# One-hots before the total: VectorE's order in the message loops of a graph network

## The diff under test

In each pair VectorE makes the one-hots of the pair two ahead before the total of the pair, not after it. No instruction is added or removed, and no wait is changed.

```diff
                     for n in range(PAIRS):
                         if n == 4:
                             tag(i, 1)
+                        hot(i, n + 2)
                         total(i, n)
-                        hot(i, n + 2)
                         if n < PAIRS - 1:
                             half_total(i, n + 1)
                         if n:
                             add(i, n - 1, blks)
```

## The computation

```python
edge_emb = _mlp(edge_features, ew1, eb1, ew2, eb2)
for w1, b1, w2, b2 in [(m0w1, m0b1, m0w2, m0b2), (m1w1, m1b1, m1w2, m1b2)]:
    h_src, h_dst = (node_emb[src], node_emb[dst])
    m_fwd = _mlp(jnp.concatenate([h_src, edge_emb, h_dst], axis=-1), w1, b1, w2, b2)
    m_bwd = _mlp(jnp.concatenate([h_dst, edge_emb, h_src], axis=-1), w1, b1, w2, b2)
    new_emb = node_emb + segment_sum(m_fwd, dst) + segment_sum(m_bwd, src)
    node_emb = _mlp(new_emb, aw1, ab1, aw2, ab2)
```

## Baseline

| what | value |
|---|---|
| median of 3 runs | 5302.28 us |
| the profiled execution, time / span | 5336.5 us / 5334.7 us |
| TensorE matmul busy | 3540.4 us (66%) |
| VectorE busy | 2637.6 us (49%) |
| GpSimd busy | 3141.2 us (59%) |
| ScalarE busy | 996.4 us (19%) |
| first layer's loop, 2068 to 2733 us: TensorE / VectorE / GpSimd busy | 530.71 / 480.24 / 382.56 us |
| its granted TensorE clock | 0.85 |
| second layer's loop, 3135 to 3801 us: TensorE / VectorE / GpSimd busy | 465.37 / 431.08 / 356.55 us |
| its granted TensorE clock | 0.81 |

### Profiler output for the unedited kernel

How to read it: one execution, slowest core, us unless ns; L and a number is a source line. 1 busy time by engine, 2 the same in 40 slices (tenths; PEclk the granted TensorE clock), 3 DMA queues, 4 the chain that set the end, 5 groups by cost and what they waited for, 6 DMA issues and landing times.

```text
span 5334.7 us, 79634 instructions
## 1 busy us (share of the span) xinstructions
PE 3540.4 (66%) x16960; PEld 2750.0 (52%) x16961; DVE 2637.6 (49%) x8890; ACT 996.4 (19%) x2388; POOL 3141.2 (59%) x3298
## 2 busy tenths in 40 slices
PE   6876648888844447778877777777689444334444
PEld 4665537777633335666656544444566333323333
DVE  6333346665243435777764366666442444454433
ACT  2321210000100003222226522222463000000001
POOL 1077777777177763555556455555551777657772
PEclk9998975555555558888888988888896555555555
DMA  4043432223211144666576566666762222411123
GB/s 112 5 128 132 133 109 52 53 53 50 27 52 52 52 47 110 155 154 155 152 139 174 138 157 155 155 153 155 140 161 87 53 52 53 43 49 52 52 53 31
DMA packets 471920, 511.49 MB, mean 96 GB/s; under 512 B 117733, under 2 KB 383134, under 8 KB 471727
## 3 DMA queue, kind: packets, MB, share of 16 engines
q0 software_dynamic: 138144, 348.28, 27.2%
q1 hardware_dynamic: 333712, 162.40, 12.6%
HBM read 368.30 MB, written 142.14 MB: 96 GB/s over the span
## 4 chain that ended last, share of the span: by engine, by line
PE 37%; issue 18%; POOL 17%; DMA 13%; DVE 8%; DVEq 3%; ACT 2%; POOLq 1%; SPq 0%; ACTq 0%
POOL arena L667 9%; PE psum L1684 8%; PE psum L1667 8%; POOL records L661 7%; PE psum L1677 3%; DMA arena<-table_x,gather_index_ring 3%; PE psum L1664 3%; DMA arena<-table_h,gather_index_ring 3%; PE psum L1701 3%; DMA arena<-table_y,gather_index_ring 3%; DMA arena<-backward_messages,run_of_lane 2%; DVE arena L1221 2%; PE psum L1642 2%; DVE arena L1158 2%; PE psum L1640 2%
## 5 line engine op out<-in xcount | busy, mean ns | idle before, releaser
L1667 PE MATMUL psum<-arena 128*128 128x128 f32 x3456 | 1107.6, 463 | 923.1 <-DMA arena<-table_x,gather_index_ring 340.6
L1158 DVE TENSOR_TENSOR arena<-arena,psum 128x128 f32 (+1 forms) x2844 | 818.2, 288 | 1253.3 <-PE psum L1667 982.7
L1667 PEld LDWEIGHTS psum<-arena 128*128 128x128 f32 x3456 | 835.8, 324 | 1096.5 <-DVE arena L1158 798.5
L667 POOL DMA_INDIRECT arena<-table_uw,gather_index_ring x864 | 830.4, 961 | 754.1 <-DVE arena L1245 369.4
L1684 PE MATMUL psum<-arena 128*128 x1728 | 573.3, 462 | 0.0
L667 POOL DMA_INDIRECT arena<-table_y,gather_index_ring x432 | 408.5, 946 | 261.6 <-DMA table_y<-arena 113.7
L667 POOL DMA_INDIRECT arena<-table_h,gather_index_ring x432 | 410.4, 950 | 234.3 <-issue 111.5
L661 POOL DMA_INDIRECT records<-arena,sort_index_ring x392 | 380.5, 971 | 258.3 <-DVE arena L1058 140.2
L667 POOL DMA_INDIRECT arena<-table_x,gather_index_ring x432 | 409.9, 949 | 197.2 <-issue 108.5
L667 POOL DMA_INDIRECT arena<-x_in_rows,gather_index_ring x432 | 422.2, 977 | 142.7 <-issue 116.9
L1677 PE MATMUL psum<-ident,arena 128*128 128x128 f32 x868 | 221.3, 344 | 319.3 <-DVE arena L1221 195.8
(11 more groups left out here) (263 smaller groups left out, 4931.1 us busy)
## 6 DMA issues: line engine op xcount, KB each, us to landing
backward_messages<-arena SPq DMA_DIRECT2D x108, 516.0 KB, 4.9
arena<-records SPq DMA_DIRECT2D x108, 512.0 KB, 4.0
arena<-table_uw,gather_index_ring POOLq DMA_INDIRECT x864
arena<-ea_in_rows SPq DMA_DIRECT2D x98, 128.0 KB, 2.4
table_y<-arena SPq DMA_DIRECT2D x25, 384.0 KB, 2.3
arena<-x_in_rows,gather_index_ring POOLq DMA_INDIRECT x432
arena<-table_h,gather_index_ring POOLq DMA_INDIRECT x432
arena<-table_y,gather_index_ring POOLq DMA_INDIRECT x432
```

Source lines behind the costliest of these rows:

```text
L667: pool.indirect_dma_start(out=gat_sb[:, n, k, 0:wide], out_offset=None, in_=rows, in_offset=bass.IndirectOffsetOnAxis(ap=gring[:, 2 * n + ...
L1158: dve.tensor_tensor(slot, slot, ps, ALU.add).then_inc(p_added, 1)
L1667: last = pe.matmul(sum_ps[n % 2][:, k * 256:k * 256 + D], onehot[:, n % 4, k, :], gat_sb[:, n, k, 0:D], start=True, stop=True)
```

## On the chip

Faster: a run takes 2.8% less time than it did.

| | before | after |
|---|---|---|
| median | 5310.72 us (4 runs, 5294.98 to 5326.14) | 5166.59 us (4 runs, 5152.73 to 5171.48) |
| ratio, 95% interval | | 0.9716 [0.9691, 0.9741] |
| profiled execution, time / span | 5336.5 / 5334.7 us | 5170.31 / 5168.5 us |
| first layer's loop, first to last total | 749.7 us | 698.1 us |
| second layer's loop, first to last total | 746.7 us | 636.8 us |

The kernel is 144 us faster. In the two profiled executions the spans differ by 166 us, as that of before lies above all its timed runs; 161.5 of the 166 us are in the two loops. The medians give the size of the gain, the traces where it lies.

A forecast was written before the change was run, and what follows sets the result against it. Once the one-hots come first, VectorE's own work was to bound the second layer's full-clock pairs, TensorE and ScalarE the first layer's. Gains of 80 and about 33 us, 113, taken as 110, gave 5192 us, between 5150 and 5250.

The forecast's parts named there:

- a cycle through two engines: Second layer's full-clock pair: total, one-hots, transposes, local products, next total take 2.67 us; one-hots made earlier fill VectorE's idle time.
- What bounds a pair then: Second layer at full clock, after the change: VectorE's own work, 2.39 us a pair, against TensorE's 2.20 us.
- The length of the loops: The two message loops, each 27 rounds of eight pairs, were taken as about 665 us long, rounds as 24.7 us.
- Rates of waiting: TensorE's waits for one-hots: 82.6 us in 500 us of the second layer, 28.8 us in 600 us of the first.
- the sum of 113 us: Both message loops' gains together: 80 us in the second layer and about 33 us in the first, taken as 110.
- The discount on the second layer: Of 4.1 us waiting a round, about 3 us won, as some 5 pairs yield 0.28 instead of 0.47 us; 80 us.
- The first layer: TensorE waits for one-hots only once a round: 1.3 us a round, about 33 us, nearly all won; pairs between unchanged.
- TensorE's clock: In the two loops, named only for the slower ending: the clock stays low longer, the kernel ends at 5320 us.
- The gathers: GpSimd's 16 gathers a round need 20.2 us; rounds shrink to about 21.5 us, close to that limit but not reaching it.
- The way to the other side: Each total 0.4 us later before the relu and the round's last sums, the clock low longer: 5320 us.

## Review

### Why the prediction was right, and by how much it fell short

It forecast 5192 us, between 5150 and 5250, and faster with a chance of 0.92; measured were 5166.59 us, a gain of 144 us where 110 were forecast.

**The main cause** is what the prediction named, a cycle through two engines: total, one-hots of the pair two ahead, transposes on TensorE, local products, next total. The one-hots need nothing of the total and only stood behind it in VectorE's list. Moved further back, behind the next half total, with the work unchanged, they made the full-clock pair 0.61 us longer, just the half total's time, and the kernel 257 us slower (ratio 1.0495). Moved ahead, they took TensorE's wait for one-hots from 195.7 to 41.5 us in the two loops, and the loops became 161.5 us shorter. A superfluous one-hot in VectorE's idle time of the kernel before cost nothing (ratio 1.0008). The Trainium skill, "PSUM — Partial Sum Buffer", section "Engine vs sequencer instructions", states that VectorE's queue is strictly first in, first out. The trace agrees: in the kernel with the one-hots behind the half total they started 1.21 us after the total (3504.54 against 3503.33 us), although all they needed was there.

**What bounds a pair then** was forecast as VectorE's own work, 2.67 us less 0.28 us of idle time, 2.39 us, in the second layer. The engine was right: one more operation of 0.2 us there made its loop 26.7 us longer. The size was off: from total to total a full-clock pair now takes 2.22 to 2.29 us. The 0.28 us had been read in the two pairs of a round that hold a small copy besides. In the kernel before the other full-clock pairs of the two rounds looked at have 0.36 to 0.41 us:

```profile
3508.52 0.69 DVE L1245 TENSOR_TENSOR arena<-arena,psum 128x512 f32<-128x512 f32 x1 [0.41 <-PE psum L1684]
...
3511.20 0.69 DVE L1245 TENSOR_TENSOR arena<-arena,psum 128x512 f32<-128x512 f32 x1 [0.37 <-PE psum L1684]
```

And once VectorE has no idle time, each operation starts some 0.08 us ahead of the recorded end of the one before it. So a full-clock pair gave 0.39 us with the copy and 0.46 us without it, not 0.28.

**The length of the loops** was the plainest error. They were taken as 665 us each; from the first to the last total they are 749.7 and 746.7 us, 27.7 us a round and not 24.7. The prediction's own row could have told: 22 waits in 600 us, one in each round, make 27.3 us a round. Rates of waiting read in the middle of a loop were multiplied by too short a length: the sum of 113 us becomes about 127 us with the right one. The discount on the second layer, 3 of 4.1 us a round, was too cautious as well. That loop gave 110 us, where 80 were forecast.

**The first layer** was forecast to gain only where TensorE waits for one-hots once a round, 1.3 us a round or 33 us (27 times 1.3 is 35). Place right, size low: the gap between a round's first two totals fell from 3.64 to 2.13 us and gave 44.9 us, the next one 9 us, the loop 51.6 us. That the pairs between hardly change was right too, and so was the reason, TensorE's and ScalarE's work. A further operation on VectorE left that loop at 698.1 us, and the rows of the kernel after show another cycle there, which holds no VectorE operation:

```profile
2431.14 0.38 PE L1697 MATMUL psum<-inv_type_count,arena 128*128 x2 [0.42 <-ACT arena L884]
...
2432.13 0.38 PE L1677 MATMUL psum<-ident,arena 128*128 128x128 f32 x2
...
2432.55 0.39 ACT L876 ACTIVATE arena<-psum 128x256 f32<-128x256 f32 x1 [1.75 <-PE psum L1677]
...
2432.82 0.62 ACT L884 ACTIVATE arena<-arena 128x512 f32<-128x512 f32 x1
...
2433.79 0.38 PE L1697 MATMUL psum<-inv_type_count,arena 128*128 x2 [0.42 <-DVE edge_weight L1261]
```

TensorE's small products and sums, the next transposes, ScalarE's copy of them, and only behind it in ScalarE's list the relu, whose total had been ready since 2431.71 us; then the next sums, 2.65 us after the last. The reduce named in the last row isn't what they wait for: by the code they need that of two pairs before, and they start 0.35 us behind the relu's end, as they do in the first row. This is a reading of rows; no run shortened that cycle.

**TensorE's clock** rising sooner wasn't in the sum. A change of the clock stood only in the sentence on how the time could end slower, with the opposite sign. With the one-hots moved in the first pair of each round alone, the gap behind it, whose order hadn't changed, gave 22.9 us in the two loops. The local products of the third pair took 1.30 to 1.91 us in the 27 rounds of the second layer before, so for a part at least they ran at 1.2 GHz, and 1.03 to 1.13 us then, at 2.4 GHz. TensorE's idle 1.25 us at the round's start had fallen away before that. The Trainium skill, "TensorE: Matmul & The Clock Gate", section "What's actually happening", says that the default is the throttled clock and activity releases it. The trace agrees: in the round of the second layer looked at, behind 2.29 us of idle at the last round's end, the granted clock of the kernel before is 0.50 in the first two pairs, 0.77 in the third and 1.00 in the fourth, while TensorE works. So in that kernel the first gap gave 85.7 us and the clock about 23 in the next one; all other gaps together took back about 15, which leaves the 94 us that its loops became shorter. In some rounds the clock rose within the second pair already (its local products took less than 1.8 us in 23 of 54 rounds), so a small part of the 85.7 us is the clock's too; it wasn't separated.

**The gathers** stayed short of the limit, as forecast. 16 gathers of 1.03 us and 0.3 us between them make 21.3 us of a round that now takes 23.6 us in the second layer and 25.9 us in the first. VectorE's wait for them in the loops rose from 16.1 to 29.3 us.

**The way to the other side**, the totals of a round's last pair coming later, hardly shows: the gaps across the rounds' ends grew by 12.9 us in all. Of these 10.1 us are in the first layer, and 10.5 us were there too with the one-hots moved in the first pair alone, where the last pair's order is that of before. So the last pair's order isn't what makes them; what does was not taken apart.

### What to carry to other kernels

In a software pipeline over several engines, look for an operation that another engine waits for and that stands behind a waiting one without needing it: two idle times that mirror each other (TensorE waits for VectorE's one-hots, VectorE for TensorE's products) mark such a cycle, though neither engine is full. Its length is the sum of what lies on it, and taking an operation out of it gains until an engine's own list or another cycle is the longer: here VectorE's list in the second layer, and in the first, by its rows, a cycle of TensorE and ScalarE of 2.65 us, when a pair had taken 2.68 us before. Wait rates should be multiplied by the length between the first and the last instruction of the loop, and the start of each round, where TensorE's clock is low, is to be costed by itself: here two gaps of eight gave three quarters of the gain. And a wait that the profile puts down to one instruction should be held against the waits in the code: here it named a reduce where the relu was waited for.

### What the runs showed of the hardware

A VectorE operation costs less in a gapless row than its record says: one-hots recorded as 0.28 us start 0.20 us apart, and a total recorded as 0.68 us is followed 0.59 us later (3307.37 to 3307.96 us). Adding up recorded durations would overstate a full pair.

GpSimd's gathers took 1033 ns on average against 961, with the same instructions. The added time is in those that start while VectorE makes a half total, both of whose inputs lie in SBUF. Of the 856 gathers in the two loops 55 did so before, and took 1.17 us on average, and 232 after, with 1.26 us and up to 1.46. All the others took 0.95 us on average in both kernels and 1.02 at most, also those that start during a total, which has one input in PSUM. The second layer's loop moved 175 GB/s instead of 149, but traffic alone doesn't explain it: in the kernel with the one-hots behind the half total it was 126 and 130 GB/s in the two loops, and the gathers still took 991 ns. No run moved the half totals away from the gathers.
